# A fused attention and mixture-of-experts layer: another orientation of the kv products, another mask and another order of stages

## The edit

- kv swaps its operands: the 32 columns of values and ones are the weights and 128 columns of exponentials pass through them, with four groups of output partitions. The result, features along the free axis, is masked on VectorE (`kv_mask`), turned by two f32 transposes on TensorE (`kv_turn`) and copied into the attention weights on ScalarE (`kv_weights`).
- The positions come from two products in place of five; the running counts are kept for both token halves (`cum`), and VectorE computes them in `route_a`.
- The order of stages changes on all five engines, and the transpose of `ext` has lag 2 in place of 3.
- After the first part SyncE reads its first table value before it waits for the scatters.

```diff
-BANK_M = [(8, 1), (5, 1), (8, 1)]
-M_RT, M_KV, M_POS = range(3)
+BANK_M = [(8, 1), (5, 1), (5, 1), (8, 1)]
+M_RT, M_KV, M_TURN, M_POS = range(4)
...
-        kvmask = sb("kvmask", [P, 18], F32)
+        kvmask = sb("kvmask", [P, P], F32)
...
-        mcum = sb("mcum", [P, E], F16)
+        cum = sb("cum", [P, 2, 2, E], F16)
...
+        kvs = sb("kvs", [P, 2, P], F32)
...
-        m_kv = bM[:, 0:256].rearrange("p (j n c) -> p j n c", j=8, n=2)
+        m_kvT = bM[:, 0:256].rearrange("p (i f) -> p i f", i=2)
+        m_kv = bM[:, 0:256].rearrange("p (i g n c) -> p g i n c", i=2, g=4, n=2)
...
-                pipeline(sp, [(7, x2_turn), (7, twin), (0, load), (3, ext_turn)])
+                pipeline(sp, [(0, load), (7, x2_turn), (7, twin), (2, ext_turn)])
...
-                sp.wait_ge(tail, 16 * (E + 1))
...
-                for p in range(2):
-                    sp.wait_ge(scat[p], 64 * NB // 2)
...
+                    if isinstance(t, int) and t == 0:
+                        sp.wait_ge(tail, 16 * (E + 1))
+                        for q in range(2):
+                            sp.wait_ge(scat[q], 64 * NB // 2)
...
-                pipeline(pool, [(3, norms), (None, variances), (2, bias), (7, ln2_lo), (1, w_part), (8, scatter),
-                                (7, tokens)])
+                pipeline(pool, [(3, norms), (None, variances), (7, ln2_lo), (7, tokens), (2, bias), (8, scatter),
+                                (1, w_part)])
...
+                def kv_weights(b, p):
+                    act.wait_ge(kvs_turned, b + 1)
+                    need(act, o_done, b)
+                    nc.scalar.activation(
+                        kvw[:, :, 16:80].rearrange("p (g i) (n c) -> p g i n c", i=2, n=2)[:, :, :, :, 0:16], m_kv,
+                        ACT.Copy).then_inc(m_read, 1)
...
-                pipeline(act, [(2, xt_copy), (1, w_part), (8, odds), (2, squares), (7, x2_hi), (2, qk_hi),
-                               (None, roots), (4, exp(0)), (4, exp(1)), (5, inverse), (3, v_copy), (4, exp(2)),
-                               (4, exp(3))])
+                pipeline(act, [(2, xt_copy), (4, exp(0)), (8, odds), (2, squares), (2, qk_hi), (7, x2_hi),
+                               (5, kv_weights), (4, exp(1)), (None, roots), (1, w_part), (5, inverse), (3, v_copy),
+                               (4, exp(2)), (4, exp(3))])
...
-                def kv_weights(b, p):
+                def kv_mask(b, p):
                     dve.wait_ge(kv_done, b + 1)
-                    need(dve, o_done, b)
-                    nc.vector.tensor_tensor(
-                        out=kvw[:, :, 16:80].rearrange("p j (n c) -> p j n c", n=2)[:, :, :, 0:16], in0=m_kv,
-                        in1=kvmask[:, 0:16].unsqueeze(1).unsqueeze(1).to_broadcast([P, 8, 2, 16]),
-                        op=ALU.mult).then_inc(m_read, 1)
+                    need(dve, kvs_turned, b)
+                    nc.vector.tensor_tensor(out=kvs[:], in0=m_kvT, in1=kvmask[:].unsqueeze(1).to_broadcast([P, 2, P]),
+                                            op=ALU.mult).then_inc(m_read, 1)
...
+                    dve.wait_ge(both_set, b + 1)
+                    need(dve, cum_set, 2 * b)
+                    nc.vector.tensor_tensor(out=cum[:, p, 1], in0=cum[:, p, 0], in1=both[:, p, 0],
+                                            op=ALU.add).then_inc(cum_set, 1)
+                    dve.wait_ge(cum_set, 2 * b + 1)
+                    need(dve, pos_done, b)
+                    nc.vector.tensor_tensor(out=cum[:, (p + 1) % 2, 0], in0=cum[:, p, 1], in1=both[:, p, 1],
+                                            op=ALU.add).then_inc(cum_set, 1)
...
-                    nc.vector.tensor_tensor(out=cum1[:], in0=mcum[:], in1=both[:, p, 0], op=ALU.add).then_inc(cum_st, 1)
...
-                    nc.vector.tensor_tensor(out=mcum[:], in0=cum1[:], in1=both[:, p, 1], op=ALU.add).then_inc(cum_set, 1)
...
-                pipeline(dve, [(1, ln1_stats), (6, residual), (8, route_a), (7, ln_2), (6, ln2_stats), (2, sums),
-                               (5, kv_weights), (8, route_b), (2, split), (None, roots), (1, ln_1), (5, divide)])
+                pipeline(dve, [(6, residual), (8, route_a), (7, ln_2), (1, ln1_stats), (5, kv_mask), (6, ln2_stats),
+                               (2, sums), (8, route_b), (2, split), (None, roots), (1, ln_1), (5, divide)])
...
                 def kv(b, p):
+
                     free_bank(m_read, BANK_M, M_KV, b)
                     pe.wait_ge(q_read, reads_before(BANK_Q, Q_V, b) + 1)
                     for t in range(2):
                         pe.wait_ge(z_exp, 4 * b + 3 + t)
-                        for j in range(8):
-                            last = mm(m_kv[:, j].rearrange("p n c -> p (n c)"), ek[:, t, P * j:P * j + P],
-                                      vx[:, p, t, j, :], start=(t + j == 0), stop=False, skip_group_check=True)
+                        for i in range(2):
+                            for g in range(4):
+                                j = 2 * g + i
+                                last = mm(m_kvT[32 * g:32 * g + 32, i, :], vx[:, p, t, j, :], ek[:, t, P * j:P * j + P],
+                                          start=(t + i == 0), stop=False, skip_group_check=True)
                     last.then_inc(kv_done, 1)
 
+                def kv_turn(b, p):
+                    pe.wait_ge(m_read, reads_before(BANK_M, M_KV, b) + 1)
+                    free_bank(m_read, BANK_M, M_TURN, b)
+                    for i in range(2):
+                        last = nc.tensor.transpose(bM[:, P * i:P * i + P], kvs[:, i, :], ident_f[:])
+                    last.then_inc(kvs_turned, 1)
+
                 def attend(b, p):
 
                     free_bank(n_read, BANK_N, N_OUT, b)
-                    pe.wait_ge(m_read, reads_before(BANK_M, M_KV, b) + 1)
+                    pe.wait_ge(m_read, reads_before(BANK_M, M_TURN, b) + 1)
                     pe.wait_ge(z_exp, 4 * b + 2)
...
                 def positions(b, p):
-                    pe.wait_ge(both_set, b + 1)
-                    need(pe, cum_set, b)
+                    pe.wait_ge(cum_set, 2 * b + 1)
                     free_bank(m_read, BANK_M, M_POS, b)
-                    mm(m_pos[:, 0, :], tri[:], both[:, p, 0, :], start=True, stop=False, skip_group_check=True)
-                    mm(m_pos[:, 0, :], ones[:], mcum[:], start=False, stop=True, skip_group_check=True)
-                    mm(m_pos[:, 1, :], tri[:], both[:, p, 1, :], start=False, stop=False, skip_group_check=True)
-                    mm(m_pos[:, 1, :], ones[:], mcum[:], start=False, stop=False, skip_group_check=True)
-                    mm(m_pos[:, 1, :], ones[:], both[:, p, 0, :], start=False, stop=True,
+                    o = m_pos.rearrange("p t e -> p (t e)")
+                    mm(o, tri[:], both[:, p].rearrange("p t e -> p (t e)"), start=True, stop=False, skip_group_check=True)
+                    mm(o, ones[:], cum[:, p].rearrange("p t e -> p (t e)"), start=False, stop=True,
                        skip_group_check=True).then_inc(pos_done, 1)
 
-                pipeline(pe, [(8, router), (2, ln1_turn), (4, features(0)), (2, qk), (5, kv), (4, features(1)),
-                              (8, positions), (5, attend), (3, v), (4, features(2)), (4, features(3)), (5, w_out)])
-
-
-                pe.wait_ge(cum_set, NB)
+                pipeline(pe, [(2, ln1_turn), (8, router), (4, features(0)), (2, qk), (5, kv), (4, features(1)),
+                              (5, kv_turn), (4, features(2)), (8, positions), (5, attend), (4, features(3)), (3, v),
+                              (5, w_out)])
+
+
+                pe.wait_ge(cum_set, 2 * NB)
...
-    mask = np.zeros((P, 18), np.float32)
+    mask = np.zeros((P, P), np.float32)
     for r in range(P):
-        mask[r, HD * (r // F):HD * (r // F) + HD] = 1.0
-        mask[r, 16 + r // F] = 1.0
+        h = r % 16 // HD
+        mask[r, F * h:F * h + F] = 1.0
```

More of the change, by code:

```diff
@@ L167, in build @@
         gap = sb("gap", [P, 2, 2], F32)
-        cum1 = sb("cum1", [P, E], F16)
         zbias = sb("zbias", [P, 1], F32)
@@ L227, in build @@
         z_done, z_exp = sem("z_done"), sem("z_exp")
-        kv_done, kv_set, m_read, n_read = sem("kv_done"), sem("kv_set"), sem("m_read"), sem("n_read")
+        kv_done, kvs_turned, m_read, n_read = sem("kv_done"), sem("kvs_turned"), sem("m_read"), sem("n_read")
         o_done, lden_set, rden_set, div_st = (
@@ L236, in build @@
             sem(n) for n in ("rt_done", "rt_st", "both_set", "pos_done", "slot_set"))
-        cum_set, cum_st = sem("cum_set"), sem("cum_st")
+        cum_set = sem("cum_set")
         scat = [sem(f"scat{i}") for i in range(2)]
@@ L348, in _ @@
                 nc.gpsimd.memset(ones[:], 1.0).then_inc(pset, 1)
-                nc.gpsimd.memset(mcum[:], 0.0).then_inc(pset, 1)
+                nc.gpsimd.memset(cum[:], 0.0).then_inc(pset, 1)
                 nc.gpsimd.memset(vx[:, :, :, :, 16:32], 1.0).then_inc(pset, 1)
```

(22 more changed lines are left out.)

## The program it belongs to

```python
def _feature_map(x, rf):                      # 16 heads of 8 numbers, 64 features
    proj = jnp.einsum('bhnd,fd->bhnf', x, rf) / jnp.sqrt(jnp.float32(NUM_FEATURES))
    norm = jnp.linalg.norm(x, axis=-1, keepdims=True)
    return jnp.exp(proj - norm)
...
kv = jnp.einsum('bhnf,bhnd->bhfd', k_prime, v)
normalizer = jnp.einsum('bhnf,bhf->bhn', q_prime, k_prime.sum(axis=2))
out = jnp.einsum('bhnf,bhfd->bhnd', q_prime, kv)
out = out / (normalizer[..., None] + 1e-06)
out = jnp.transpose(out, (0, 2, 1, 3)).reshape(b, n, HIDDEN)
return jnp.einsum('bnh,oh->bno', out, w_out) + b_out
...
x = x + _L0_attn_ref(_layernorm(x, axis=-1), ...)
# experts: top 2 of softmax(x @ gate_w.T), then w2 @ (silu(w1 @ x) * (w3 @ x)), weighted
x = x + _L0_ffn_ref(_layernorm(x, axis=-1), ...)
```

## The kernel as it stood

| | us |
|---|---|
| Median of the timed runs | 919.62 |
| Profiled execution, its own time | 910.59 |
| Profiled execution, its span | 908.7 |
| Attention part, about 0 to 526 us, of which TensorE busy between 250 and 364 us | 93.15 of 114 |
| Expert part, about 526 to 870 us, of which TensorE busy | 308.79 of 344 |
| Final additions and stores, about 870 to 908 us | 38 |

### One profiled run, no edit

The page is one execution under the profiler, slowest core; times in us unless marked ns, Lnnn a source line. Parts: engine busy times, 40 slices in busy tenths (PEclk is TensorE's granted clock), DMA queues, the critical chain, the costliest instruction groups (busy, mean ns, idle before and its releaser), DMA issues.

```text
span 908.7 us, 25698 instructions
## 1 busy us (share of the span) xinstructions
PE 726.3 (80%) x6817; PEld 590.8 (65%) x6818; DVE 572.6 (63%) x2006; ACT 461.0 (51%) x879; POOL 390.9 (43%) x580
## 2 busy tenths in 40 slices
PE   2889878887977978778889409999999999999900
PEld 1667656755765756665666307888888888888800
DVE  4454565556546565456553446888888888888846
ACT  4775466555546556456554214555555555555500
POOL 4224355445445445455453442444444444444410
PEclk9997688778768788688886659999999999999955
DMA  4422534334242353435342142222222322222169
GB/s 116 93 57 66 105 77 95 88 86 97 67 107 70 78 105 80 100 65 108 78 92 65 42 107 43 60 62 63 56 59 57 65 61 54 59 59 59 40 219 336
DMA packets 187500, 77.10 MB, mean 85 GB/s; under 512 B 152005, under 2 KB 183239, under 8 KB 187472
## 3 DMA queue, kind: packets, MB, share of 16 engines
q1 hardware_dynamic: 173184, 54.83, 28.5%
q0 software_dynamic: 8704, 17.06, 6.3%
q10 hardware_dynamic: 5584, 4.87, 1.6%
HBM read 19.64 MB, written 23.50 MB: 47 GB/s over the span
## 4 chain that ended last, share of the span: by engine, by line
PE 49%; DVE 13%; DMA 11%; issue 10%; SPq 7%; ACT 5%; POOL 2%; DVEq 2%; POOLq 0%; ACTq 0%
PE bM L879 12%; PE bN L893 7%; PE z L955 6%; DMA extT<-ext 6%; PE z L959 5%; PE z L957 5%; PE bQ L843 4%; DVE act_f L787 3%; SPq L297 3%; PE z L865 3%; DMA eq<-yb 3%; PE bQ L976 2%; ACT gate L550 2%; PE bQ L975 2%; PE bQ L977 2%
## 5 line engine op out<-in xcount | busy, mean ns | idle before, releaser
L445 POOL DMA_INDIRECT yb<-y,put_id x144 | 142.2, 988 | 187.6 <-DVE put_id L810 163.1
L430 POOL DMA_INDIRECT xs<-rows,slot x128 | 126.8, 991 | 148.0 <-issue 85.6
L955 PE MATMUL z<-xlT,w_hi 128*128 128x256 f16 x576 | 158.5, 275 | 21.8 <-DMA xlT<-xs 12.3
L957 PE MATMUL z<-xlT,w_hi 128*128 128x256 f16 x576 | 157.9, 274 | 0.0
L959 PE MATMUL z<-xlT,w_lo 128*128 128x256 f16 x576 | 157.9, 274 | 0.0
L879 PEld LDWEIGHTS bM<-vx,ek 128*128 128x128 f32 x1024 | 149.1, 232 | 5.4 <-DVE order L699 2.2
L550 ACT ACTIVATE gate<-z 128x512 f32<-128x512 f32 x144 | 86.0, 597 | 127.6 <-PE z L959 127.6
L879 PE MATMUL bM<-vx,ek 128*128 128x32 f32 x1024 | 145.9, 308 | 1.6 <-DVE order L699 1.4
L787 DVE TENSOR_TENSOR act_f<-z,gate 128x512 f32<-128x512 f32 x144 | 99.6, 692 | 42.2 <-ACT gate L550 39.7
L975 PE MATMUL bQ<-w_hi,act_hi 128*128 x576 | 111.6, 221 | 1.3 <-DVE act_lo L796 1.3
L977 PE MATMUL bQ<-w_hi,act_lo 128*128 x576 | 107.9, 219 | 0.0
(11 more groups left out here) (132 smaller groups left out, 1312.7 us busy)
## 6 DMA issues: line engine op xcount, KB each, us to landing
eq<-yb SPq DMA_DIRECT2D x32, 256.0 KB, 5.7
w_st<-wffn SPq DMA_DIRECT2D x32, 192.0 KB
xall<-x SPq DMA_DIRECT2D x32, 128.0 KB
rows<-rows SPq DMA_DIRECT2D x32, 128.0 KB, 2.2
out<-xall ACTq DMA_DIRECT2D x16, 256.0 KB, 5.8
yb<-y,put_id POOLq DMA_INDIRECT x144, 2.3
xs<-rows,slot POOLq DMA_INDIRECT x128
xlT<-xs SPq DMA_TRANSPOSE x72, 2.7
```

The source lines that it names most:

```text
L430: pool.indirect_dma_start(out=xs[:, :], out_offset=bass.IndirectOffsetOnAxis(ap=slot[:, p, 2 * k + t:2 * k + t + 1], axis=0), in_=rows[:, ...
L445: pool.indirect_dma_start(out=yb[:, :], out_offset=bass.IndirectOffsetOnAxis(ap=put_id[:, p, h:h + 1].bitcast(U32), axis=0), in_=y[:, p, h ...
L955: mm(o, w_h[:, bass.ds(e, 1), w, c].rearrange("p o n -> p (o n)"), xlT[:, p, 0, :], start=(w == 0), stop=False, skip_group_check=True)
L957: mm(o, w_h[:, bass.ds(e, 1), w, c].rearrange("p o n -> p (o n)"), xlT[:, p, 1, :], start=False, stop=False, skip_group_check=True)
```

## Measured

Run time went down by 10.7%.

The changed kernel takes 810.66 us (median, runs from 807.89 to 813.99) against 919.62 us before, 109 us less; the ten timed runs before went from 903.68 to 927.74 us. The ratio is 0.8933 (95% interval 0.8885 to 0.898), or 97 us, because ratios here go by runs within 1.5% of the fastest of the same kernel, which before are the two of 903.68 and 912.21 us. So the gain is 97 to 109 us, and the profiled spans give 99.

A forecast was written before the change was run, and what follows sets the result against it. TensorE's chain of waits in the attention loop was taken as the bound: 2.7 + 1.5 - 0.4 - 0.6 - 1.2 = 2.0 us a batch, 62 us over some 31 iterations, plus about 1 us, giving 858 us (828 to 892).

The forecast's parts named there:

- TensorE is packed more densely, which may hold its clock down. For that I take off 1.2 us.: Attention loop: denser TensorE work may lower its clock and the serial chain takes over, together a 1.2 us deduction a batch.
- serial chain: Attention loop: inverse, divide, output projection, residual, routing reads and kv take over, 13.7 us between kvs; shares the 1.2 us deduction.
- The wait for the transposed `ext`: TensorE's wait in the attention loop, 1.9 us a batch: issued one iteration earlier, most of it goes, say 1.5 us.
- kv, 2.7 us less a batch: kv products on TensorE in the attention loop: from 4.7 us a batch to 1.5 to 2.2 us, about 2.7 us less.
- Transposes 0.4 us and waits 0.6 us: Costs a batch in attention: two f32 transposes on TensorE, 0.43 us; mask, transpose and copy ahead of attention products, 0.6 us.
- The 1 us for positions and the later wait: Two-product positions and the later tail wait: together worth about 1 us of the kernel.
- The rival, a stall of the three-engine handoff for 930 us: Attention loop: handoff stalls in in-order queues, costs 4 to 5 us a batch, about 930 us; chance of slower 0.05.

## Review

### Why the prediction was wrong in size

The main cause of the measured gain of 97 to 109 us is the place of the `ext` transpose in SyncE's in-order queue, not the cheaper kv. With SyncE's list changed alone the kernel took 837.3 us beside 915.55 us; with kv changed alone 893.27 us; and the changed kernel with SyncE's list put back took 941.0 us beside 920.81 us, slower than before. In profiled spans the list alone gives 74.1 of 99.1 us. The direction was right, and both parts had been named as gains.

- **"TensorE is packed more densely, which may hold its clock down. For that I take off 1.2 us."** This is the step that failed. That term also stood for the serial chain through division and routing. The clock went the other way: the granted clock of the attention part rose from 0.79 to 0.91 as the waits went, and with SyncE's list alone changed TensorE was busy for 39.3 us less over the run with the same products (687.0 instead of 726.3 us), a gain of 1.3 us a batch where the forecast had a loss of 1.2. The fear was not baseless: with three times the kv work on TensorE the clock between 200 and 300 us was 0.88, and the qk products took 2.04 to 2.07 us in every whole batch of that stretch, where the changed kernel has 1.12 to 2.07 us. But the effect is small beside that of the waits. Before, a 4.08 us wait for the transposed `ext` was followed by a granted clock of 0.50 and a kv of 6.66 us where the next batch's took 3.65 us. The forecast read 6.67 us and saw the low clock, but did not ask what had come just before. Without that deduction its own sum is 2.7 + 1.5 - 0.4 - 0.6 = 3.2 us a batch, 99 us over 31 batches and about 820 us. That this lies close to the measured time is luck, as kv is credited there with too much and the wait with too little.
- **The wait for the transposed `ext`, booked at 1.5 us a batch.** Right in mechanism, too small in size. The forecast counted seven batches in 114 us, 16.3 us each and 1.9 us of wait; over the whole run a batch was 15.1 us and the wait 40.5 / 31 = 1.3 us. Yet taking it away alone gave 78 us, 2.4 us a batch over 32 batches, since the products behind such a wait had run at the low clock as well: with SyncE's list alone changed kv took 29.1 / 8 = 3.6 us instead of 4.7. It was also no plain wait but a closed circle: features and qk, squares, second-norm copy, low half, `x2T` transpose, and behind it in the same queue the next `ext` transpose. Time saved on TensorE inside such a circle comes back as waiting: with kv changed alone the wait rose from 40.5 to 83.8 us over the run.
- **kv, 2.7 us less a batch.** Undersized as TensorE time: it went from 4.7 to 1.2 us, 3.5 us less. Oversized as time of the kernel: alone it gave 22 us (0.7 us a batch), on top of SyncE's list 11 us, since there TensorE waited 66.7 us over the run for the mask and the copy that the new kv needs. At the high clock the 32 passes went from 3.49 to 1.08 us. The Trainium skill, page "TensorEngine Tiling (Array Packing)", section "When to Use Tiling", advises for a moving side of 32 columns to swap it with the stationary side and use four column tiles. Its section "Theoretical Speedup" gives up to 4 times for that. By these two times the factor is 3.2.
- **Transposes 0.4 us and waits 0.6 us.** The transposes measured 0.44 us. The wait for the mask is 10.8 / 8 = 1.35 us, more than twice the estimate; in the changed kernel TensorE has room for it, as three times the kv products cost only 1.2 of 2.2 us a batch. The 1 us for positions and the later wait was not measured by itself.
- **The serial chain then takes over.** The outline fits the trace: TensorE is busy for 73 us of 100 after, VectorE for 83, and TensorE waits for VectorE's mask and division for 1.35 + 1.9 = 3.3 us a batch. The price was too high: the 13.7 us from one kv to the next that the forecast read at the end of the attention part held an old kv of 4.92 us, and a batch now takes 12.0 us. What sets these 12.0 us no run has shown.
- **The rival, a stall of the three-engine handoff for 930 us, did not happen** with SyncE's new list. With the old lists on the other engines it showed in part: 66.7 us of waiting for mask and copy over the run, 2.1 us a batch, at 826.53 us in all.
- **The new lists of the other engines are no gain by themselves.** With the old kv and SyncE's new list they, and the new position products with them, took the kernel from 837.3 to about 868 us; with the new kv they belong to a kernel of 810.66 us instead of 826.53 us, a difference that the intervals of the two ratios (0.8885 to 0.898 and 0.8923 to 0.9066) do not settle. In the changed kernel the mask waits on VectorE behind routing and norms, while features products fill TensorE; that was only read from the traces, no list was run by itself.

### What to carry to other kernels

In a pipeline with in-order queues, follow what stands ahead of a late transfer in its own queue: an issue that waits for the end of another batch's chain can close a circle through every engine, and reordering one list of four stages was worth 78 us here, about three quarters of the gain. Price a TensorE wait with the products behind it, at the granted clock that they ran at, and never take a deduction for the clock without a row that shows it fall for that reason. A gain on an engine inside such a circle turns into waiting until the circle is cut, so run the parts of a change alone and together before naming the one that pays.

### What the runs showed of the hardware

**TensorE's clock also fell without a wait.** With SyncE's list alone changed, these windows (columns as above, TensorE alone) show the old kv at full clock and the attention products right behind it at half:

```profile
235.05:238.54 3.49, 3.49 (x33) 1.00 0.77 148
238.54:239.43 0.89, 0.81 (x11) 1.00 0.75 160
239.43:242.73 3.30, 3.30 (x35) 0.55 0.37 98
```

The 32 passes took 3.37 us there and 1.93 us in the changed kernel. TensorE had been busy with the 32-column kv passes and idle for less than 0.1 us between. In the kernel with kv changed alone the attention products took 1.93 us in all six batches between 200 and 300 us. But with both kv and SyncE's list changed they took 2.81 to 3.60 us in six of the seven whole batches of that stretch. In the changed kernel the low clock falls on the qk products instead, which took 2.07 us from 263.73 us at a granted clock of 0.50, and 1.12 us from 238.84 us at 1.00. So the place in the batch where the clock falls goes with the order of stages and the waits between them, and not with the new kv by itself; what makes it fall is not shown.

**VectorE's small instructions stretched to the end of GpSimd's.** The timeline of the changed kernel:

```profile
239.22 1.26 DVE L708 TENSOR_TENSOR gap<-best 128x2 f32<-128x2 f32 x1
239.52 0.92 POOL L416 TENSOR_TENSOR w_lo<-w_st,w_hi 128x384 f32 x1
```

A subtraction of 2 columns takes 1.26 us and ends at 240.48, when GpSimd's 384-column subtraction ends at 240.44. Between 200 and 300 us the mean of this instruction went from 173 to 1102 ns, that of `hit` from 192 to 510 and that of the cast to `slot` from 170 to 483: some 1.6 us a batch on the engine that is now the busiest. It comes with the new lists: with them and the old kv the means are 1157, 557 and 500 ns, and with the old lists on the other engines, new kv and SyncE's new list, 204, 192 and 170 ns. The Trainium skill, page "GPSIMD Engine Reference", section "1. Specifications", says that GpSimd shares its SBUF interfaces with VectorE and contends with instructions of two SBUF inputs or in a 2-port mode. `gap` and `hit` have two SBUF inputs, and for them the trace agrees; the cast has one, and which case it is under is not shown. No run here moved the GpSimd instruction away to prove it.
